# Two expert layers around an attention layer on one core: one register per tile on the DMA-issuing engine, routing in single batches, and an earlier schedule

## The edit

SyncE reads only the row address of a tile. An expert's region is now 4096 rows apart (`REG = 1 << 12`) instead of 2176, so that the address shifted right by 12 is the expert; the spare pads move into the gap behind the first expert's rows. The first four tiles' weight copies are issued together, ahead of the wait for the scattered rows, and their rows after that. FFN 1 is routed in eight groups of one batch instead of six groups, with one more early list (after batch 4 of it). `START` and `STEP0[1]` move most of the attention and FFN 1 by some half-steps. At the start VectorE routes the first batch between the statistics of the batches.

```diff
-GROUPS = ((1, 2, 2, 3), (2, 1, 2, 1, 1, 1))
+GROUPS = ((1, 2, 2, 3), (1,) * NB)
...
-REG = T + P
+REG_BITS = 12
+REG = 1 << REG_BITS
 SPARE = NS - K * T // P
-XROWS = E * REG + SPARE * P
+SPARE_AT = T + 2 * P
+XROWS = E * REG
...
-CHECKS = tuple(tuple((m, full_after(m)) for m in ms) for ms in ((3, 4, 5), (3, 5, 6, 7)))
+CHECKS = tuple(tuple((m, full_after(m)) for m in ms) for ms in ((3, 4, 5), (3, 4, 5, 6, 7)))
...
-STEP0 = (4, 45)
-START = (56, 59, 62, 66, 72, 80, 88, 97)
+STEP0 = (4, 44)
+START = (54, 57, 60, 63, 74, 82, 90, 98)
...
-            def load_tile(f, c):
-                s = c % RING
+            rows_at = {}
+            def load_weights(f, c):
                 first_of = (0,) + tuple(n for _, n in CHECKS[f])
                 if c in first_of:
                     sp.wait_ge(tables_ready[f], first_of.index(c) + 1)
                 w = c % WR
-                e = nc.sync.value_load(tile_tab[0:1, f, 0, c:c + 1], min_val=0, max_val=E - 1)
-                at = nc.sync.value_load(tile_tab[0:1, f, 1, c:c + 1], min_val=0, max_val=XROWS - P)
+                rows_at[f, c] = nc.sync.value_load(tile_tab[0:1, f, 1, c:c + 1], min_val=0, max_val=XROWS - P)
                 if c >= WR:
                     sp.wait_ge(up_ps_ready[f], c - WR + 1)
                 if f == 0 and c == 0:
                     sp.wait_ge(w13_all_loaded, 32)
-                sp.dma_start(w13[f][:, w:w + 1, :, :], w13_all[:, bass.ds(e, 1), :, :]).then_inc(w13_loaded[f][w], 16)
+                sp.dma_start(w13[f][:, w:w + 1, :, :], w13_all[:, bass.ds((rows_at[f, c] >> REG_BITS).with_bounds(min_val=0, max_val=E - 1), 1), :, :])\
+                    .then_inc(w13_loaded[f][w], 16)
+
+            def load_rows(f, c):
+                s = c % RING
...
-                sp.dma_start(xg[f][:, s, :], sorted_rows[f][bass.ds(at, P), :]).then_inc(xg_loaded[f][s], 16)
+                sp.dma_start(xg[f][:, s, :], sorted_rows[f][bass.ds(rows_at[f, c], P), :]).then_inc(xg_loaded[f][s], 16)
+
+            def load_tile(f, c):
+                load_weights(f, c)
+                load_rows(f, c)
...
             def step(f, c, half):
-                if half == 0 and 0 <= c + AHEAD < ALWAYS:
+                if half == 0 and c == -AHEAD:
+                    for i in range(AHEAD):
+                        load_weights(f, i)
+                if half == 0 and 0 <= c + AHEAD < AHEAD:
+                    load_rows(f, c + AHEAD)
+                if half == 0 and AHEAD <= c + AHEAD < ALWAYS:
                     load_tile(f, c + AHEAD)
...
-            for n in range(NL):
+            load_stats(0)
+            for n in range(1, 5):
                 load_stats(n)
-                if n:
-                    load_shift(n - 1)
-            load_shift(NL - 1)
+                load_shift(n - 1)
             route_top(0, 0)
             route_choose(0, 0)
+            load_shift(4)
             route_count(0, 0)
             place_rows(0, 0)
             place_sums(0, 0)
             slot_rows(0, 0)
+            for n in range(5, NL):
+                load_stats(n)
+                if n > 5:
+                    load_shift(n - 1)
+            load_shift(NL - 1)
```

More of the change, by code:

```diff
@@ L37 @@
 ALWAYS = NS - 2
-REG = T + P
+REG_BITS = 12
+REG = 1 << REG_BITS
 SPARE = NS - K * T // P
-XROWS = E * REG + SPARE * P
+SPARE_AT = T + 2 * P
+XROWS = E * REG
+assert SPARE_AT + SPARE * P <= REG
 YROWS = K * T + (E + SPARE) * P
@@ L387, in spare_pads @@
                 for f in range(2):
-                    sp.dma_start(sorted_rows[f][E * REG:XROWS, :].rearrange("(n p) r -> p n r", p=P),
+                    sp.dma_start(sorted_rows[f][SPARE_AT:SPARE_AT + SPARE * P, :].rearrange("(n p) r -> p n r", p=P),
                                  pad_rows[:, E:E + SPARE, :]).then_inc(pads_written, 16)
-            def load_tile(f, c):
-                s = c % RING
+            rows_at = {}
+            def load_weights(f, c):
                 first_of = (0,) + tuple(n for _, n in CHECKS[f])
@@ L528, in _ @@
                        allow_small_or_imprecise_dtypes=True)
-            g.iota(spare_row[:], [[P, NS]], base=E * REG - (NS - SPARE) * P, channel_multiplier=0,
+            g.iota(spare_row[:], [[P, NS]], base=SPARE_AT - (NS - SPARE) * P, channel_multiplier=0,
                    allow_small_or_imprecise_dtypes=True).then_inc(consts_ready, 1)
@@ L703, in write_pad @@
                     act.wait_ge(consts_ready, 3)
-                first = nc.scalar.value_load(pad_tab[0:1, f, e:e + 1], min_val=0, max_val=E * REG - P)
+                first = nc.scalar.value_load(pad_tab[0:1, f, e:e + 1], min_val=0, max_val=XROWS - P)
                 nc.scalar.dma_start(sorted_rows[f][bass.ds(first, P), :], pad_rows[:, e, :]).then_inc(pads_written, 16)
```

## The program it belongs to

```python
def moe(h):                                   # 2048 x 128, 8 experts, 512 hidden
    scores = h @ gate_w.T
    mult1, mult2, idx = sparse_mixer_top2(scores, 0.01)   # two experts a token, masked softmax weights
    out = 0
    for e in range(8):
        w_tok = mult1 * (idx[:, 0] == e) + mult2 * (idx[:, 1] == e)
        out += w_tok[:, None] * ((silu(h @ w1[e].T) * (h @ w3[e].T)) @ w2[e].T)
    return out

x = x + 0.5 * moe(layernorm(x))
x = x + linear_attention(layernorm(x), W_qkv, W_proj, b_proj)   # relu(q), relu(k), 4 heads, within a batch
x = x + 0.5 * moe(layernorm(x))
```

## The kernel as it stood

| | before |
|---|---|
| time of the profiled execution | 349.09 us |
| its span | 347.2 us |
| TensorE busy | 276.1 us (80%) |
| VectorE busy | 151.1 us (44%) |
| ScalarE busy | 137.4 us (40%) |
| GpSimd busy | 160.8 us (46%) |
| GpSimd, scatter of routed rows (L488) | 64 of 971 ns |
| GpSimd, scatter of a tile's results (L495) | 74 of 976 ns |
| chain that ended last | TensorE 30%, SyncE's queue (SPq) 26%, issue 14%, GpSimd 11%, VectorE 9% |

### One profiled run, no edit

One profiled execution on the slowest core, in us unless ns is written; L12 is line 12 of the kernel. 1 busy time (PEld: TensorE's weight loads), 2 busy tenths in 40 slices (PEclk: granted clock), 3 DMA queues, 4 the chain that ended last, 5 costly groups with the idle time before them and its releaser, 6 DMA issues.

```text
span 347.2 us, 7853 instructions
## 1 busy us (share of the span) xinstructions
PE 276.1 (80%) x2250; PEld 259.6 (75%) x2250; DVE 151.1 (44%) x675; ACT 137.4 (40%) x370; POOL 160.8 (46%) x200
## 2 busy tenths in 40 slices
PE   1761897998989969978891477999999999997930
PEld 1550797898989969978781366898999999997930
DVE  7887333122222164546863356474554222221351
ACT  5740332343434435654540324445353444443410
POOL 6577677542323333442377405765646333332330
PEclk9999999999999999999998569999999999999995
DMA  6992699865665677633013433266667666656763
GB/s 168 394 405 94 237 222 295 274 226 182 224 228 203 216 236 233 212 106 114 9 47 116 158 107 129 80 207 219 219 211 261 233 209 229 223 182 213 240 200 107
DMA packets 43449, 68.27 MB, mean 197 GB/s; under 512 B 5616, under 2 KB 29552, under 8 KB 43280
## 3 DMA queue, kind: packets, MB, share of 16 engines
q1 hardware_dynamic: 36688, 57.58, 48.8%
q0 software_dynamic: 4416, 9.12, 8.0%
q10 hardware_dynamic: 2304, 1.07, 1.1%
HBM read 16.79 MB, written 12.15 MB: 83 GB/s over the span
## 4 chain that ended last, share of the span: by engine, by line
PE 30%; SPq 26%; issue 14%; POOL 11%; DVE 9%; DMA 5%; ACT 4%; ACTq 0%; POOLq 0%; DVEq 0%
PE bank L1231 15%; SPq L397 9%; POOL sorted_rows L488 7%; PE bank L1241 6%; SPq L417 6%; SPq L403 5%; SPq L398 5%; DMA xg<-sorted_rows 2%; POOL rstd L481 2%; PE bank L1282 2%; DMA Y<-results 2%; POOL results L495 2%; ACT xrow L592 1%; PE bank L1297 1%; DVE stats L724 1%
## 5 line engine op out<-in xcount | busy, mean ns | idle before, releaser
L1231 PE MATMUL bank<-xT,w 128*128 128x128 f32 x1184 | 151.1, 282 | 2.9 <-DVE hT L933 1.7
L1231 PEld LDWEIGHTS bank<-xT,w 128*128 128x128 f32 x1184 | 143.2, 197 | 5.1 <-DVE hT L933 2.4
L495 POOL DMA_INDIRECT results<-y,xg x74 | 72.2, 976 | 102.4 <-ACT y L648 96.3
L933 DVE TENSOR_TENSOR hT<-bank,silu 128x512 f32<-128x512 f32 x74 | 51.0, 689 | 114.0 <-PE bank L1231 107.2
L1241 PE MATMUL bank<-w_sb,hT 128*128 x592 | 79.8, 278 | 1.1 <-ACT y L648 1.1
L488 POOL DMA_INDIRECT sorted_rows<-xrow,slot x64 | 62.1, 971 | 37.5 <-DVE slot L835 17.9
L1241 PEld LDWEIGHTS bank<-w_sb,hT 128*128 128x128 f32 x592 | 72.1, 192 | 2.8 <-issue 1.5
L579 ACT ACTIVATE silu<-bank 128x512 f32<-128x512 f32 x74 | 44.1, 596 | 38.7 <-PE bank L1231 38.0
L648 ACT ACTIVATE y<-bank,xg 128x128 f32<-128x128 f32 x74 | 27.1, 367 | 40.6 <-PE bank L1241 37.8
L579 ACT ACTIVATE xT<-bank 128x128 f32<-128x128 f32 x74 | 20.5, 277 | 53.2 <-PE bank L1213 52.2
L481 POOL TENSOR_TENSOR rstd<-var_eps,minus_half 128x2 f32<-128x2 f32 x24 | 17.0, 710 | 32.3 <-DVE var_eps L731 31.9
(11 more groups left out here) (134 smaller groups left out, 226.7 us busy)
## 6 DMA issues: line engine op xcount, KB each, us to landing
w<-w_all SPq DMA_DIRECT2D x74, 512.0 KB, 3.5
xg<-sorted_rows SPq DMA_DIRECT2D x74, 65.0 KB, 2.8
w_all<-w_in SPq DMA_DIRECT2D x2, 2048.0 KB, 11.5
Y<-results SPq DMA_DIRECT2D x16, 256.0 KB, 3.6
w_sb<-w_in SPq DMA_DIRECT2D x1, 2048.0 KB
results<-y,xg POOLq DMA_INDIRECT x74, 3.1
sorted_rows<-pad_rows ACTq DMA_DIRECT2D x16, 65.0 KB
X<-x_in SPq DMA_DIRECT2D x8, 128.0 KB, 2.8
```

Source lines behind the costliest of these rows:

```text
L495: g.indirect_dma_start(out=results[f], out_offset=bass.IndirectOffsetOnAxis(ap=xg[f][:, s, C:C + 1].bitcast(I32), axis=0), in_=y[f][:, s, ...
L933: v.tensor_tensor(hT[:, c % PR, :], up_ps[:], silu[:, c % PR, :], ALU.mult).then_inc(hT_ready[f], 1)
L1231: last = mm(ps[:, cols], w13[f][:, c % WR, i, cols], xT[:, c % PR, :], start=True, stop=True)
```

## A guess before measuring

The prediction took SyncE's queue to bound FFN 0 until attention joins, then TensorE, with a further loss between the FFNs behind GpSimd's scatters. Its terms: 352 - 6 - 2 - 5 = 339 us, range 328 to 347.

## Timing with the edit

Faster: a run takes 4.3% less time than it did.

The changed kernel takes 335.92 us (median of 4, 335.07 to 337.55) against 351.83 us for the kernel before in the same comparison: a ratio of 0.9565, with a 95% interval of 0.9484 to 0.9645. The profiled execution took 335.07 us, with a span of 333.3 us. Each ratio in this document is taken over fast executions alone, those not more than 1.5% above the fastest of the same kernel, while the times are medians over all, so a ratio can differ a little from the quotient of two medians.

The account below looks back on a forecast made before the run.

Parts of the forecast that it names:

- SyncE's queue sets FFN 0's pace and TensorE does afterwards: FFN 0 before attention joins: SyncE needs 3.02 us a tile; without the second read about 2.5, so TensorE's 2.79 limits.
- The gain is not 0.60 but about 0.23 us a tile, or some 6 us over the 26 tiles: FFN 0, tiles loaded before attention: dropping the 0.60 us second register read gains only down to TensorE's pace, some 6 us.
- more scatters on GpSimd would lengthen the 11.7 us wait for a batch's rows and eat up the gain, at about 354 us: Between the FFNs: sixteen scatters, not twelve, precede the fifth batch's normalisation; chances 0.16 within 2%, 0.04 slower by over 2%.
- Of the 18.5 us that TensorE loses there I expect about 5 back: Between the FFNs, 180 to 235 us: single-batch routing starts scatters earlier and FFN 1 one step earlier, about 5 us gained.
- I put that at 2 us: Start of FFN 0: first four weight copies go out while SyncE would wait for scattered rows, a lead worth 2 us.
- The reordered start and the end stay as they are, within 1 us: Kernel's start and end: the new order at the start and the end change the time by no more than 1 us.
- the other terms: Weights ahead at the start of FFN 0, 2 us, and routing and schedule between the FFNs, about 5 us.
- the first term: FFN 0 before attention: without the second register read TensorE replaces SyncE as the limit, some 6 us over 26 tiles.

## Afterwards

### Why the prediction came out right in the time and wrong in its terms

The main cause of the 16 us is the one register read that SyncE no longer makes for each tile. Made alone in the kernel before, it takes the time from 349.62 to 334.5 us (ratio 0.9584), as much as the whole change (0.9565). With the second read put back in the changed kernel, 348.75 us are left, a ratio of 0.9954 to the kernel before, though the experts' regions stay 4096 rows apart there. The other three parts (weights ahead, routing and schedule, the new start) come to next to nothing together.

**That SyncE's queue sets FFN 0's pace and TensorE does afterwards: right.** Before, SyncE took 3.02 us for a tile's two reads and two DMA issues. With one read it takes 2.48 us, and TensorE's 2.79 us are the limit: from tile 10 to tile 26 of FFN 0 the changed kernel starts a tile every 2.78 to 2.79 us.

**"The gain is not 0.60 but about 0.23 us a tile, or some 6 us over the 26 tiles": the term that was mis-sized.** The read alone gives 8.1 us over those 26 tiles (77.36 us from tile 0 to tile 26 instead of 85.49). Half of that falls before tile 10, where it wins 0.41 us a tile (32.74 us instead of 36.81 for ten tiles); even with one read the tiles there are 3.27 us apart, so TensorE's 2.79 us isn't the limit yet. What sets the pace there wasn't isolated. From tile 10 to tile 26 it wins 0.25 us a tile (44.62 us instead of 48.68), near the forecast. Moreover, the 0.23 us are the difference of two undisturbed paces, and a queue without slack also hands on disturbances: from the weight copy of tile 10 to that of tile 26 (66.27 to 116.99 us) SyncE took 3.17 us a tile in the kernel before and not 3.02. With the read put back in the changed kernel the loss over these 16 tiles is 0.37 us a tile (50.52 us instead of 44.62). In the kernel before the issue of a row fetch, mostly 0.44 us, now and then took longer:

```profile
82.65 1.00 SPq L417
...
95.38 1.01 SPq L417
```

These two (chain of the kernel before) come with tile steps on TensorE of 3.85 us (from tile 13 to 14) and 4.21 us (17 to 18). But the long issue itself isn't what held those tiles, since it is that of the tile after. Tile 14's rows had been issued at 79.63 us; 120 of the fetch's 128 packets were in by 81.89 us, the last eight only by 83.51, and TensorE waited for them:

```profile
84.24 0.33 PE L1213 MATMUL bank<-ident,xg 128*128 128x128 f32 x1 [0.90 <-DMA xg<-sorted_rows]
```

Tile 18 is the same: issued at 92.40 us, 120 packets in by 95.04, the last eight by 96.48, TensorE's start at 97.01. A long issue and a late remainder of the fetch before it thus come together. With the one read alone an issue took 1.86 us:

```profile
99.48 1.86 SPq L419 DMA_DIRECT2D xg<-sorted_rows  x1
```

and the changed kernel has one of 1.79 us, at 91.15 us. In both kernels the tiles there follow each other at 2.79 us all the same: SyncE, faster than TensorE, has a lead to live on.

**A term that the prediction didn't have: FFN 1's tail.** SyncE enters FFN 1 with a lead, but at 3.0 us a tile and more it uses it up against TensorE's 2.79. From tile 50 to tile 73 the kernel before needs 69.15 us; with the read alone it needs 65.90, with the whole change 65.95, and with the read put back 70.97 us. So 3 to 5 us lie where the prediction saw no bound by SyncE; the chain before did go through SyncE's queue there, from 292 to 315 us. Of the 3.2 us by which the changed kernel is faster here, 2.8 come from tile 68 to 71, where the lead of the kernel before is gone and a row fetch lands late (chain):

```profile
314.91 4.64 DMA xg<-sorted_rows
```

**That more scatters on GpSimd would lengthen the 11.7 us wait for a batch's rows and eat up the gain, at about 354 us: it didn't happen.** The longest wait of that kind is 3.3 us after, and what FFN 0 wins isn't lost between the FFNs: with the read put back the kernel is 6.1 us behind the changed one at tile 26 and 7.1 us at tile 50.

**"Of the 18.5 us that TensorE loses there I expect about 5 back": too much.** Undoing the routing and the schedule costs 2.7 us (338.65 us), with intervals that overlap. The wait of 11.7 us for a batch's rows did go, FFN 1's first tile starts 20.2 us earlier than before, and TensorE is busy for 43.92 instead of 36.47 us from 180 to 235 us; but the kernel is then at a later tile in that window. From tile 36 to tile 50 it needs 84.79 us before, 85.24 after, 84.35 with the old schedule in the changed kernel. A fixed window compared across two kernels that are 10 us apart showed a gain that the tiles don't show. The time won before FFN 1's first tile (19.1 us from tile 36 to 37, against 28.8 before) is spent again up to tile 50: 66.1 us, with TensorE busy for 57.1 us at a granted clock of 0.88, against 56.0 us, 50.0 and 0.97 before. What sets those 85 us in all wasn't isolated.

**"I put that at 2 us", the weights ahead: nothing to be seen in the time.** With the first four weight copies beside their rows again tile 5 does come 2.1 us later, but the lead is gone by FFN 1's first tile, and the kernel takes 335.36 us against 335.92.

**"The reordered start and the end stay as they are, within 1 us": wrong for the start.** The first tile starts 3.1 us later than before. With VectorE's old start put back it comes 2.0 us earlier; the waits show GpSimd held for 6.0 us by the late variances, ahead of its first scatter, with the new start and for 1.8 us at most with the old. The kernel then takes 333.16 us, 2.8 us less, a difference within the spread of its executions.

The sum of 13 us came close to 16 because two errors offset each other: the register read was worth 15 us, two and a half times its term of 6, while the other terms, 7 us by the forecast, net to about zero. The mechanism of the first term was right; that the sum fits is luck.

### What to carry to other kernels

Where the chain runs through the queue that issues the transfers, count its instructions per tile, register reads among them: bringing the queue's pace from 3.02 to 2.48 us, below TensorE's 2.79, was worth 15 us in the whole kernel and 8.1 us over FFN 0's first 26 tiles, where the difference of the undisturbed paces says 6. Take the slower queue's pace from many tiles rather than from one undisturbed step, and remember that here the kernel with a lead rode over the same disturbances that the one without handed on. Follow such a change tile by tile (when does tile n start, before and after) rather than in fixed windows. A reordering on one engine that moves a small result later has to be held against the other engines' program order: one longer wait ahead of the first scatter delayed the first tile by 2.0 us.

### What the runs showed of the hardware

The trace names SyncE's register read from SBUF TENSOR_LOAD. The two successive reads of a tile in the kernel before, and then the one that the changed kernel keeps (line, count, shortest/median/longest in ns):

```profile
L397 SPq TENSOR_LOAD <-tile_tab x74: 262/854/1017, 22.4 to 321.8; - x74
L398 SPq TENSOR_LOAD <-tile_tab x74: 262/282/972, 23.2 to 323.0; - x74
```

```profile
L403 SPq TENSOR_LOAD <-tile_tab x74: 262/856/1092, 24.7 to 305.2; - x74
```

So the first read, just behind a DMA issue, has a median of 0.85 us and the second of 0.28 us, with some 0.3 us of further steps behind each. Taking one away saved 0.54 us of 3.02, and the remaining one still carries the dear first read. Why the first is dear wasn't tried. The shift that replaces the second read can't be told apart in the period of 2.48 us. The Trainium skill (page "Runtime: NRT & Kernel Launch", section "Instruction fetch mechanics") gives about 200 ns a register for TENSOR_LOAD, where it speaks of what the runtime adds to a program, and calls such loads a round trip. The medians here, of a kernel's own reads, are above that: 282 ns for the second read and 854 ns for the first.

A row fetch's issue on SyncE, 0.44 us as a rule, took 1.0 to 1.9 us in each of these traces a few times in FFN 0. On each of the nine issues of over 0.8 us in the kernel before, and on seven of ten in the changed one, falls a 16 KB packet of the DMA queue of kind "instruction", which moves 21 of them in a whole execution. Beside the issue at 82.65 us it ran from 82.11 to 83.03 us (DMA view of 82 to 83.2 us):

```profile
q8 instruction: 1, 0.02, 4.8%
```

That is a coincidence in time and no proof that this packet holds the issue or the fetch's last packets; no run changed it.
